# Attention logits: source terms of some groups of chunks fetched by indirect DMA instead of one-hot matmuls

## The edit

The nodes' source terms are also copied to a small table in device memory, one row of H numbers a node. In the first 11 of the 26 groups (layer 0) and the first 15 (layer 2), the four matmuls and the reduction for the source terms are left out, and so are the loads and one-hot matrices that they alone use. In their place GpSimd issues one indirect DMA a chunk (176 and 240 of them), which fetches for each of the 128 edges the row of its source node straight to where the reduction would have put it. At most 8 are in flight. The two additions of source and destination terms wait for all of them. The other groups are as before.

```diff
+            self.table, self.terms = dd("TAB" + g, [N, H * (C + 1)]), dd("TERM" + g, [N, H])
...
+            self.asT = at(o, T, H)
...
-    gats = [Gat("a0", "L0_gnn", 4, 64, 1e-16), Gat("a2", "L2_gnn", 8, 32, 0.0)]
+    gats = [Gat("a0", "L0_gnn", 4, 64, 1e-16, 11), Gat("a2", "L2_gnn", 8, 32, 0.0, 15)]
...
     def source_sp(e, a):
...
-        e.wait_ge(*of(a.g, "table"))
+        e.wait_ge(*of(a.g, "term"))
+        e.dma_start(rows(a.terms, P), a.asT).then_inc(*land("gat_t", a.g, "terms"))
+        e.wait_ge(*of(a.g, "terms"))
...
     def source_dve(e, a):
...
             settle(e, e.tensor_reduce(dst.rearrange("p h t -> p t h"), tmp, AX, ALU.add), "gat_v")
+            if dst is a.asN:
+                e.tensor_copy(a.asT, dst.rearrange("p h t -> p t h")).then_inc(*put("gat_v", a.g, "term"))
...
+    def logits_pool(e, a):
+        e.wait_ge(*of(a.g, "terms"))
+        for k in range(16 * a.ng):
+            if k > 7:
+                e.wait_ge(*of(a.g, "term", k - 8))
+            e.indirect_dma_start(out=a.as_[:, k, :], out_offset=None, in_=a.terms[:, :],
+                                 in_offset=bass.IndirectOffsetOnAxis(ap=eidx[:, k:k + 1], axis=0)).then_inc(
+                *land("logit_g%d" % (k % 8), a.g, "term", k))
+
     def logits_sp(e, a):
         for i in range(KC // 16):
+            if i > 1:
+                e.wait_ge(*of(a.g, "looked", i - 2))
             for j, src in enumerate((SLR, DLR, STR)):
-                if i > 1:
-                    e.wait_ge(*of(a.g, "looked", i - 2))
+                if i < a.ng and j != 1:
+                    continue
...
     def logits_pe(e, a):
...
-            for c in range(16 // per):
+            for c in range(16 // per if i >= a.ng else 0):
...
     def logits_dve(e, a):
...
                 for j, v in enumerate(a.pieces[i % 2]):
+                    if i < a.ng and j != 1:
+                        continue
                     ins = e.tensor_scalar(v, v, iotaP[0:(P, P, T)[j], :], None, ALU.is_equal)
...
-            for c in range(16 // per):
+            for c in range(16 // per if i >= a.ng else 0):
                 e.wait_ge(*of(a.g, "asmm", i, c))
...
+        for k in range(16 * a.ng - 8, 16 * a.ng):
+            e.wait_ge(*of(a.g, "term", k))
         e.wait_ge(*last("logit_v"))
         settle(e, e.tensor_tensor(a.as_, a.as_, a.ds_[:, :, 0:H], ALU.add), "logit_v")
...
     def gpsimd_program(e):
...
         r = rest(e, r + 1)
         r = rest(e, r + 1)
+        logits_pool(e, gats[0])
         r = rest(e, r + 1)
         pass_pool(e, gats[0].run)
...
+        logits_pool(e, gats[1])
         r = rest(e, r + 1)
         pass_pool(e, gats[1].run)
```

More of the change, by code:

```diff
@@ L1880, in program, with __init__ @@
     class Gat:
-        def __init__(self, g, pre, H, C, eps):
-            self.g, self.pre, self.H, self.C, self.eps = g, pre, H, C, eps
-            self.table = dd("TAB" + g, [N, H * (C + 1)])
+        def __init__(self, g, pre, H, C, eps, ng):
+            self.g, self.pre, self.H, self.C, self.eps, self.ng = g, pre, H, C, eps, ng
+            self.table, self.terms = dd("TAB" + g, [N, H * (C + 1)]), dd("TERM" + g, [N, H])
             o = S0 + 6250
```

## What the kernel has to compute

```python
def _L2_gnn_ref(x, edge_index, W, att_src, att_dst, bias, gamma, beta):
    N, E = (3125, 50000)
    IN, H, C = (256, 8, 32)          # layer 0: H, C = 4, 64
    xl = (x @ W).reshape(n, H, C)
    a_src = jnp.einsum('nhc,hc->nh', xl, att_src)
    a_dst = jnp.einsum('nhc,hc->nh', xl, att_dst)
    ...
    logits = jax.nn.leaky_relu(a_src[src] + a_dst[dst], NEG_SLOPE)
    seg_max = jax.ops.segment_max(logits, dst, num_segments=n)
    ex = jnp.exp(logits - seg_max[dst])
    ...
```

## Where the time went without the edit

| | us |
|---|---|
| median of 3 runs | 8951.26 (8948.01 to 8951.96) |
| the profiled execution, its own time | 8948.33 |
| its span in the profile | 8946.6 |
| PE busy | 6549.6 (73%) |
| DVE busy | 4647.7 (52%) |
| POOL (GpSimd) busy | 3818.5 (43%) |
| ACT busy | 1001.5 (11%) |

### One profiled run, no edit

One profiled execution on the slowest core, in us unless ns is written; L12 is line 12 of the kernel. 1 busy time (PEld: TensorE's weight loads), 2 busy tenths in 40 slices (PEclk: granted clock), 3 DMA queues, 4 the chain that ended last, 5 costly groups with the idle time before them and its releaser, 6 DMA issues. The chain is left out here.

```text
span 8946.6 us, 76412 instructions
## 1 busy us (share of the span) xinstructions
PE 6549.6 (73%) x23406; PEld 3752.1 (42%) x23406; DVE 4647.7 (52%) x10961; ACT 1001.5 (11%) x2285; POOL 3818.5 (43%) x3732
## 2 busy tenths in 40 slices
PE   2695687874858868748677967756787888886686
PEld 2474353323633333336443433345333322433575
DVE  8417446776235545552236477777354387355211
ACT  0111201111210010011122011112000000000121
POOL 0388304761517737715200037600376376574232
PEclk9998755666975566659885567678656999665898
DMA  0111122332613323326301114400233376332454
GB/s 24 35 39 11 39 102 74 106 92 91 180 50 105 105 61 105 105 58 167 83 13 58 76 51 108 99 17 6 78 106 86 118 210 190 92 105 63 161 161 131
DMA packets 335711, 796.84 MB, mean 89 GB/s; under 512 B 77773, under 2 KB 189364, under 8 KB 321146
## 3 DMA queue, kind: packets, MB, share of 16 engines
q0 software_dynamic: 202752, 490.97, 21.8%
q1 hardware_dynamic: 132563, 300.99, 9.8%
HBM read 714.20 MB, written 77.06 MB: 88 GB/s over the span
## 5 line engine op out<-in xcount | busy, mean ns | idle before, releaser
L1827 PE MATMUL bank<-arena 128*125 128x256 f32 (+3 forms) x5824 | 3054.5, 631 | 765.7 <-DMA arena<-TAB,arena 348.0
L1812 POOL DMA_INDIRECT arena<-TAB,arena x2080 | 1967.3, 946 | 1594.1 <-DMA TAB<-arena 957.7
L1827 PEld LDWEIGHTS bank<-arena 128*125 128x125 f32 x5824 | 1254.4, 266 | 2564.4 <-DVE arena L1845 856.3
L1865 DVE TENSOR_TENSOR arena<-bank,arena 125x256 f32 (+3 forms) x2912 | 1359.0, 467 | 1377.4 <-PE bank L1827 1236.1
L1812 POOL DMA_INDIRECT arena<-TABa,arena x832 | 808.3, 971 | 1633.0 <-SPq L138 1376.6
L1845 DVE TENSOR_SCALAR arena<-arena 128x125 f32<-128x125 f32 x2080 | 675.7, 325 | 51.3 <-DMA TAB<-arena 51.2
L1469 POOL DMA_INDIRECT REC<-arena x400 | 509.3, 1273 | 447.4 <-DVE arena L1667 326.0
L1111 PE MATMUL bank<-arena 128*128 128x256 f32 x2048 | 485.5, 393 | 138.1 <-DVE arena L1269 71.1
L1060 POOL DMA_INDIRECT SUM<-arena x192 | 307.0, 1599 | 625.8 <-DVE arena L1281 590.9
L1278 DVE TENSOR_TENSOR arena<-bank,arena 128x512 f32<-128x512 f32 x96 | 66.4, 692 | 925.2 <-PE bank L1125 925.2
L301 PE MATMUL bank<-arena 128*125 128x256 f32 (+2 forms) x1600 | 427.6, 424 | 160.7 <-issue 40.1
(11 more groups left out here) (466 smaller groups left out, 6492.5 us busy)
## 6 DMA issues: line engine op xcount, KB each, us to landing
arena<-L_ffn_pack SPq DMA_DIRECT2D x32, 2054.0 KB, 8.7
arena<-L_ffn_pack SPq DMA_DIRECT2D x64, 1026.0 KB, 5.7
arena<-TAB,arena POOLq DMA_INDIRECT x2080, 2.8
arena<-SLR SPq DMA_DIRECT2D x52, 500.0 KB
arena<-DLR SPq DMA_DIRECT2D x52, 500.0 KB
arena<-TABa,arena POOLq DMA_INDIRECT x832, 2.8
TAB<-arena SPq DMA_DIRECT2D x20, 625.0 KB
arena<-L_ffn_b SPq DMA_DIRECT2D x96, 128.0 KB, 5.6
```

What stands on the lines that cost most here:

```text
L1812: e.indirect_dma_start(out=m.G[k % RING][:, 0:m.width], out_offset=None, in_=m.table[:, :], in_offset=bass.IndirectOffsetOnAxis(ap=eidx[:, ...
L1827: e.matmul(ps[0:P, 0:m.full], m.S[k % SRING], m.G[k % RING], start=True, stop=True).then_inc(*put("pass_p", m.g, "summed", k))
L1865: e.tensor_tensor(o, banks.of(m.g, "added", k)[0:P, 0:m.full], o, ALU.add).then_inc(*put("pass_v", m.g, "added", k))
```

## A guess before measuring

TensorE was taken to pace the 8-head loop, TensorE and block loads together the 4-head one. Gains of 56 + 140 = 196 us, less some 4 us for small tables, gave 8760 us, between 8715 and 8850.

## Timing with the edit

New time over old: 0.9769, so faster.

| | median us | runs | lowest to highest |
|---|---|---|---|
| before | 8950.88 | 8 | 8945.71 to 8954.39 |
| changed | 8743.97 | 8 | 8739.0 to 8748.75 |

The ratio is 0.9769, 95% interval 0.9759 to 0.978: 207 us less. The profiled execution of the changed kernel took 8744.96 us, its span is 8742.9.

The account below looks back on a forecast made before the run.

Parts of the forecast that it names:

- A light group would cost 5.2 us: Both group loops: 500 KB of blocks left at 96 GB/s, an estimated 5.2 us, saving 66 us and 150 us.
- 10 us off the 4-head loop: First attention layer's loop: gathers slow the block loads, taking 10 us off its 66 us saving, leaving 56 us.
- The gathers would cost 1.25 us each: 8-head loop: 240 gathers take 300 us, ending near 5029, level with TensorE near 5026; stage end set at 5036.
- The first gather of a stage would cost 8 us: Start of each stage's gathers: the first takes some 8 us, as in the pass.
- 4 us for writing the small tables: Writing the small tables costs some 4 us, most of it under the other half of the reductions.
- The other side: Both loops: gathers beside block loads cost 1.90 us, ends at 1420 and 5185, time near 8985 us; slower given 0.04.

## Afterwards

### Why the prediction was right

The changed kernel takes 8743.97 us; 8760 were forecast, between 8715 and 8850. The main cause of the gain is that TensorE, which was busy for 85% of the 4-head loop and 98% of the 8-head one, has 64 of 80 matmuls less in 26 of the 52 groups. With these matmuls put back alone, the kernel took 8938.0 us: 194 of the 207 us were gone. GpSimd, idle in both stages, takes the work over. Point by point:

- *A light group would cost 5.2 us, the time of its one block, for 11.2 and 15.2 before.* The mechanism was right, the size a little high: 4.3 us, with TensorE busy for 0.6 us of them. The rate used, 96 GB/s (at which 512,000 bytes would take 5.3 us), had been taken from a window in which the loads also waited for matmuls; in the light groups they came at 119. What was not foreseen is two longer waits, 6.3 us for the second block of the stage and 8.3 us where the first full group needs three blocks at once, for 2.8 us in most light groups: some 9 us. By luck the two errors roughly cancel: 11 x (11.2 - 4.3) less some 9 is 67 us against the 66 of the forecast; the 4-head stage gave 64.
- *10 us off the 4-head loop for gathers that slow the loads.* This term was mis-sized: it made the forecast for this stage 56 us, and is most of what the forecast gave too little. Without the gathers the 4-head stage was 2 us shorter, less than the 4 us by which two runs of the same stage differ; added to the kernel before, they moved the whole by 3.8 us, with an interval that holds zero.
- *The gathers would cost 1.25 us each and be level with TensorE in the 8-head loop.* They cost 1.27 us and end so late that VectorE waits 11.7 us for the last. Left out, they give 12.8 us there; 80 more of them make the stage 99 us longer. They are what sets its end.
- *The first gather of a stage would cost 8 us.* It cost 1.0. With these 8 us, and 7 more for which no reason was given, the changed 8-head stage was forecast at 315 us; it took 307. That was made up by another slip: the end of the stage before was read as 5176, the start of the last of its three closing operations on all logits, where the first starts at 5168.9, so the stage before was taken as 455 us instead of 448. That 140 us were forecast and 141 measured is luck.
- *4 us for writing the small tables.* They cost next to nothing: the 4-head stage starts 0.4 us later, and its table is written from 1036 us on, while VectorE still works on the destination terms until 1050.
- *The other side: a gather would cost 1.90 us as the scatter-additions of the sums do.* It did not: it cost 1.27 us. The costlier transfer was no guide to a gather, and the pass's own gathers were.

A gain by matmuls alone is still not the full account. With the blocks put back alone the kernel took 8830.3 us, 86 of the 207 us gone, so the parts are not additive:

| in the light groups | all matmuls | source matmuls out |
|---|---|---|
| all blocks loaded | 8950.9 | 8830.3 |
| one block loaded | 8938.0 | 8744.0 |

The first cell is the kernel before, without gathers; the other three have them. With the gathers added it is 8954.1, so they change little in this comparison.

Leaving out bytes alone is worth 13 us (6 to 23), matmuls alone 121, both 207. Matmuls come first, and as soon as they are gone the loads are the limit: 8.7 us a group for 1,100 KB, 4.3 for 500, near 120 to 130 GB/s either way. The reason is the shape of the load. With all blocks put back, the queue of the loads held 31.4% of the 16 DMA engines' time, which is 5 of 16, and five of its packets were under way at once for 86% of the time. When the same blocks were broadcast to 128 and 32 partitions instead of 125 and 25, in the kernel before, the commonest number at once while a block was under way was 16, a packet took 159 ns as before, a group's blocks landed in 5 us, and the kernel was 36 us faster. The Trainium skill, page "DMA: Bandwidth & Descriptors", section "Why a DMA increments its semaphore by 16 and not by 1", says that a transfer runs on the largest number of engines up to 16 that divides the slowest dimension (other than one of size 1) of both its source and its destination; by that rule 125 or 25 rows get 5 engines, and 128 or 32 get 16. The traces agree, with the 31.4% and the five packets at once, and with the 16 of the run at 128.

The loads do slow the gathers' landing: 5.2 us (median) in the light groups with 118 GB/s moved, 2.9 in the same window with the matmuls put back and 49 GB/s. It did not matter with 8 in flight, since GpSimd waited for none of them; fewer in flight were not tried.

Three things stay open. Why the first gather of the pass costs 8 us and the first of the small table 1 us is not shown. The blocks on 128 partitions were tried in the kernel before alone, not together with the change. And other splits than 15 and 20 groups were not run. As an estimate from the measured prices, one light group less in the 8-head stage ends the gathers 16 x 1.27 = 20 us sooner and TensorE's part 15.1 - 4.3 = 11 us later: 294 + 11 = 305 us for 307, so 15 is about the best there.

### What to carry to other kernels

When an engine is full and another idle in a stage, price the move by the rate of the same instruction elsewhere in the trace, and set the split where both end together: here 15 of 26 groups left VectorE waiting 12 us for the gathers, 20 left it waiting 160 us. Look at what becomes the limit once the full engine is relieved, since it decides what a light step costs; put each removed part back alone to see it. Where a queue that always has loads waiting holds a round fraction of the DMA engines (here 31%, 5 of 16), suspect how its rows are spread, and try another number of rows: here 128 were faster than 125.

### What the runs showed of the hardware

- An indirect DMA of 128 rows costs GpSimd 0.95 us and 0.30 of issue, for rows of 16 and 32 bytes as for the full rows of the pass. 416 of them beside loads and matmuls moved the whole by 3.8 us, within the noise.
- Its landing took 2.9 us (median) beside loads of 49 GB/s, and 5.2 us beside loads of 118 GB/s.
- A broadcast load of 500 KB to 125 partitions came at 119 GB/s, the three blocks of a full group (1,100 KB) at 129 GB/s; 512 KB blocks to 128 partitions landed in 3.6 to 4.6 us (median). Packets of 4,096 bytes took 159 ns (median) in both cases, five at a time for 125 partitions, and up to 16 and more at a time for 128.
- At the lower clock 16 matmuls of 24 columns with their weight loads took 0.60 us, some 38 ns each. The granted clock stayed at 0.50 even in the light groups, in which TensorE was busy for 4.83 of 38 us.
